# A vision-tower block on one core: ScalarE copies the first row of maxima before it splits the last norm

## The edit

ScalarE's program no longer has the split of the last batch's norm at the end of the first stage. It has it after the copies of the first batch's row of maxima.

```diff
                 take_tokens(b)
                 project_hi_again(b, batch_cols(b - 1))
-                split_high(b)
                 if b < B - 1:
+                    split_high(b)
                     take_transposed(b + 1, SEQ)
...
             act.sem_inc(exp_done, SCORE_RING)
             row_of_maxima(0)
+            split_high(B - 1)
             take_transposed(B, SEQ)
             exponentials(0, first=True)
```

## The computation

```python
h = _L0_tok_ref(x, W)                                   # rfft of patches, then @ W.T
h = concatenate([cls_tok, h], axis=1)                   # 4 x 1025 x 64
h = h + attention(layernorm(h))                         # one head of 64, bias from cosines
h = h + experts(layernorm(h))                           # top 2 of 8 experts, hidden 256, gelu

def attention(x):
    Q, K, V = x @ Wq.T + bq, x @ Wk.T + bk, x @ Wv.T + bv
    return softmax(Q @ K.T / sqrt(64) + bias) @ V
```

## The kernel as it stood

| what | value |
|---|---|
| time, median of 3 runs | 363.14 us |
| profiled execution: its own time, and its span | 357.53 us, 355.7 us |
| granted TensorE clock, mean | 0.952 |
| TensorE matmuls busy | 302.8 us (85%) |
| ScalarE busy | 206.2 us (58%) |
| VectorE busy | 158.3 us (45%) |
| GpSimd busy | 133.0 us (37%) |

### One profiled run, no edit

One profiled execution on the slowest core, in us unless ns is written; L12 is line 12 of the kernel. 1 busy time (PEld: TensorE's weight loads), 2 busy tenths in 40 slices (PEclk: granted clock), 3 DMA queues, 4 the chain that ended last, 5 costly groups with the idle time before them and its releaser, 6 DMA issues. The chain is left out here.

```text
span 355.7 us, 6488 instructions
## 1 busy us (share of the span) xinstructions
PE 302.8 (85%) x2521; PEld 146.3 (41%) x2521; DVE 158.3 (45%) x254; ACT 206.2 (58%) x239; POOL 133.0 (37%) x85
## 2 busy tenths in 40 slices
PE   2889889833999979979967869879899999999994
PEld 2644233411466446446656713333342224224223
DVE  3172577725373586297378772182303112110313
ACT  1133535848576657567676457856356765675560
POOL 1001262582276678559594512022020420222041
PEclk9999999968599889899999989998999999999999
DMA  7999900000000000000000000000001001000101
GB/s 177 294 347 297 180 23 1 2 0 0 2 2 2 1 0 0 0 0 0 0 2 3 3 0 2 0 2 0 2 0 29 2 0 31 0 0 2 30 2 29
DMA packets 17750, 13.03 MB, mean 37 GB/s; under 512 B 7712, under 2 KB 17314, under 8 KB 17728
## 3 DMA queue, kind: packets, MB, share of 16 engines
q1 hardware_dynamic: 13108, 8.27, 10.2%
q10 hardware_dynamic: 4620, 4.45, 4.5%
HBM read 11.67 MB, written 1.05 MB: 36 GB/s over the span
## 5 line engine op out<-in xcount | busy, mean ns | idle before, releaser
L1106 POOL TENSOR_TENSOR xs<-xs 128x1024 f16<-128x1024 f32 x32 | 69.5, 2188 | 26.7 <-ACT xs L573 24.1
L1122 POOL TENSOR_TENSOR xs<-xs 128x1024 f32<-128x1024 f32 x11 | 26.0, 2364 | 106.5 <-DVE xs L1003 106.5
L645 ACT ACTIVATE xs<-ps,b_sb 128x1024 f32<-128x1024 f32 x32 | 33.9, 1110 | 26.9 <-PE ps L1528 26.7
L568 ACT ACTIVATE xs<-ps 128x1024 f16<-128x1024 f32 x32 | 32.5, 1017 | 25.4 <-PE ps L1348 24.9
L1003 DVE TENSOR_TENSOR xs<-ps,xs 128x512 f32<-128x512 f32 x30 | 19.3, 685 | 58.2 <-PE ps L1545 44.3
L1525 PE MATMUL ps<-FA,WA 128*128 128x512 f16 x128 | 34.3, 389 | 2.7 <-ACT xs L645 2.7
L830 DVE TENSOR_REDUCE mpart<-ps 128x1 f32<-128x512 f32 x48 | 30.7, 683 | 10.7 <-PE ps L1320 10.2
L1152 PE MATMUL ps<-xs,G 128*64 128x512 f32 (+1 forms) x160 | 32.3, 538 | 0.9 <-DVE G L689 0.9
L573 ACT ACTIVATE xs<-ps 128x1024 f32<-128x1024 f32 x32 | 32.5, 1015 | 0.0
L1545 PE MATMUL ps<-xs,w_sb 128*64 128x512 f32 x128 | 32.3, 628 | 0.0
L1348 PE MATMUL ps<-QA,KA 128*128 (+1 forms) x64 | 21.4, 420 | 6.7 <-ACT QA L560 6.7
(11 more groups left out here) (219 smaller groups left out, 552.0 us busy)
## 6 DMA issues: line engine op xcount, KB each, us to landing
xs<-x_dram ACTq DMA_DIRECT2D x3, 1024.0 KB, 15.8
xs<-x_dram SPq DMA_DIRECT2D x3, 1024.0 KB, 19.3
w1f<-w_dram SPq DMA_DIRECT2D x2, 512.0 KB, 15.6
out_dram<-h_tok SPq DMA_DIRECT2D x3, 256.0 KB
wf_sb<-wf_dram SPq DMA_DIRECT2D x1, 630.0 KB
xs<-x_dram SPq DMA_DIRECT2D x1, 576.0 KB, 9.4
xs<-x_dram ACTq DMA_DIRECT2D x1, 576.0 KB, 10.6
KA<-ktab_dram SPq DMA_DIRECT2D x4, 128.0 KB, 11.9
```

Of the source, the lines that this page charges most:

```text
L568: nc.scalar.activation(Phi[:, t % PART_RING, :], banks(2 * (t % 2), 2), ACT.Exp).then_inc(phi_done, 1)
L645: nc.scalar.activation(hid(x), banks(2 * (x % 2), 2), ACT.Gelu, bias=b1_sb[:, n:n + 1], scale=1.0 / WSCALE).then_inc(gelu_done, 1)
L1106: nc.gpsimd.tensor_tensor(Plo[:, t % PART_RING, :], P32[:, t % P_RING, :], Phi[:, t % PART_RING, :], ALU.subtract).then_inc(plo_done, 1)
L1122: nc.gpsimd.tensor_tensor(esum, esum, eterm, ALU.add).then_inc(sum_ready, 1)
```

## Measured

Slower: a run takes 1.6% more time than it did.

The first comparison, four executions of each kernel, went against the forecast. The changed kernel took 360.97 us in the median (358.69 to 362.0), the kernel before 359.65 us (355.18 to 364.11), and the ratio is 1.0155 with a 95% interval of 1.0079 to 1.0232: slower, and the interval leaves open whether by more than 2%. The ratio leaves out executions that lie more than 1.5% above the fastest of their kernel, which took out 363.14 and 364.11 us of before and nothing of the changed kernel; the means of all four are 359.65 and 360.66 us. The four executions of the changed kernel had mean granted clocks of 0.933, 0.934, 0.934 and 0.947; the profiled one of before had 0.952. The clocks of the four executions of before are not on record.

What follows compares the result with a forecast made beforehand. TensorE was taken as busiest overall, but idle for 6.74 us at the change, until ScalarE's copy. About 2.2 us from earlier transposes plus 0.5 from the clock gave 2.7, from 357.53 to 355.0 us; range 351.5 to 361.5.

Steps and rivals of the forecast that it cites:

- ScalarE's copies fit into its wait for the norm: Before the split of batch 3's norm: ScalarE's copies of batch 0's row (1.07 us) move to 73.4 to 74.5 us.
- neither the split nor the low half suffers: Last batch's norm: ScalarE's split still starts at about 75.2 us, and VectorE's low half still ends at 76.56.
- the transposes start 2.2 us earlier: After the norm's low half: first scores move ahead, so transposes start near 76.65 us instead of 78.84.
- nearly all of the 2.2 us reaches the attention loop: From transposes to class row: one dependent chain through xT copy, projections and first exponentials passes on nearly all 2.2 us.
- the loop's first half-clock stretch might shorten: At 94 to 96 us, clock 0.50: entering earlier may save about 1 us of lost time, counted as about 0.5.
- the clock as a small term: TensorE's clock in the attention loop: counted as a gain of about 0.5 us beside 2.2 from the order.
- the 355.0 us: Whole kernel: expected time of the changed kernel, starting from the profiled execution of 357.53 us.
- The way to lose that the prediction named: Attention: earlier scores break up the work, the half clock lasts some 10 us longer, costing 5 us against 2.2 won.
- its figure of 360.5 us: Whole kernel: about 360.5 us from the profiled 357.53, if the half clock lasts longer in the attention.
- the forecast sum of 2.7: Whole kernel: about 2.2 us from earlier transposes plus 0.5 from the clock, under one per cent.

Runs made afterwards that it cites:

- the two later comparisons: Changed kernel, unaltered, beside the kernel before: six executions, mean 359.06 us, against 29 at 361.96; then 18, mean 357.74 us, against 19 at 360.18.
- the first trace: First profiled execution of the changed kernel, to set against the profiled kernel before: 360.12 us at mean clock 0.933, against 357.53 us at 0.952.

## Looking back

### Why the prediction was wrong on the measured time

The main cause of the measured outcome, 1.55% slower in the first four executions of each kernel, is the clock that TensorE was granted in the executions that were compared, not the new order. The kernel before takes 354.05 to 365.53 us without any edit, and its time goes with its mean clock: correlation -0.92 over 48 executions, from 354.05 to 355.34 us at 0.959 to 363.05 to 363.63 us at 0.922. The 1.55% sets two executions of before that had come out well (355.18 and 356.17 us) against four of the changed kernel at clocks of 0.933 to 0.947. The clocks of those two are not on record; among the 48, such times go with 0.949 to 0.959. The other two of before, 363.14 and 364.11 us, do not enter the ratio; over all four of each the means are 360.66 and 359.65 us, only 0.3% apart. Over all runs, 28 executions of the changed kernel have a mean of 358.44 us and 52 of before 361.13: 2.69 us less, interval 1.15 to 4.26, or a ratio of 0.9926 (0.9881 to 0.9969). The medians are 359.9 and 362.35 us. In each of the two later comparisons, made on one chip each, the changed kernel has the lower mean, by 2.9 and 2.4 us. A straight-line fit of time on mean clock, with an offset for the changed kernel, over the 76 executions whose clock is known (28 and 48) gives 2.6 us for each 0.01 of clock and 1.7 us less for the changed kernel at an equal clock (standard error 0.3).

Point by point:

- That ScalarE's copies fit into its wait for the norm, and neither the split nor the low half suffers, held. In the first trace the copies ran from 73.24 to 74.31 us, the split started at 75.03.
- That the transposes start 2.2 us earlier because the first scores no longer stand before them held: counted from the row of maxima in PSUM, 2.21 us in the first trace and as much in three more.
- That nearly all of the 2.2 us reaches the attention loop did not hold: 1.49 us did in the first trace, 1.24 to 1.79 in the others. The prediction left the clock out of this stretch. The next score matmuls and the projections came so early that more of them ran at the half clock, which cost 0.39 and 0.35 us in the first trace. With the clock held up by extra matmuls, 1.43 us at the transposes became 1.42 at the loop.
- That the loop's first half-clock stretch might shorten, for about half a microsecond, came out in that trace: the lead grew from 1.69 to 2.25 us between 87 and 109 us.
- The step that failed is the clock as a small term, and with it the 355.0 us worked out from one profiled execution at 357.53. The prediction looked at the clock only in the loop's first stretch and gave it a gain of some 0.5 us. In the first trace later stretches at about two thirds of the clock (110 to 120, 170 to 180 and 210 to 220 us) cost 1.7, 2.5 and 1.4 us. And the profiled execution of before, at a clock of 0.952, was a good one, 4.8 us under the median of 52.
- The way to lose that the prediction named, a longer half clock in the attention, is what that trace shows in part; one of its three slow stretches lies behind the attention. That its figure of 360.5 us (357.53 less 2.2 plus 5 is 360.3) comes close to the 360.12 us of the trace is luck: it took the new order to be the cause, and the means of 28 and 52 executions exclude that the new order costs time in the mean. Of four traces of the changed kernel two had all three slow stretches, one had the full clock in 210 to 220 us and one in 110 to 120. With TensorE held back to its old entry into the loop, the kernel lost time at 170 us all the same. What makes the clock fall in just these stretches is open.
- That the means of all runs lie 2.69 us apart, as the forecast sum of 2.7 had it, is luck too: the sum counted 2.2 us from the order, of which 1.2 to 1.8 reach the loop, and the interval of that difference is 1.15 to 4.26 us.

The gain itself was tested with the clock held at 0.98 to 1.00 by extra matmuls at TensorE's waits: the new order was then 0.92 us faster (0.13 to 1.74) in ten executions of each, and its transposes came 1.43 us earlier. The gain is smaller there because the four score matmuls that it takes out of the transposes' way last 0.86 us at the full clock and 1.66 at the half. Of the 2.69 us between the means, 1.7 stand at an equal clock; the other 1.0 us goes with a mean clock of 0.941 against 0.937 (the latter over the 48 executions whose clock is known), and whether the new order brings that about or the draw did is open.

One kernel's slow stretches do not lie in the same places in every execution: the clock in 110 to 120 us was 0.66 in three traces of the changed kernel and 1.00 in a fourth. The Trainium skill, "TensorE: Matmul & The Clock Gate", section "What's actually happening", says that the window in which the chip judges TensorE's activity is "free-running — it doesn't reset when your kernel starts". The traces agree in so far as they differ in this way; that the position of that window is what differs was not tried.

### What to carry to other kernels

Before a change of 1% is judged, see how far executions of one unaltered kernel spread, and set time against the mean granted clock: here one kernel covers 11 us, and four executions of each gave the wrong sign where 28 and 52 show a gain of 2.7 us. A copy that sits behind another engine's late result, and that TensorE waits for, is worth moving ahead of it when its own input is long there. A single trace can show that a dependence got shorter; where TensorE's clock falls again and again behind it, the total of that trace doesn't show what the change is worth.

### What the runs showed of the hardware

- The clock, not the work, makes most of the spread of one kernel: 354.05 us and 365.53 us with the same instructions, at mean clocks of 0.959 and 0.925.
- A busy share near full doesn't mean full clock. In 110 to 120 us of the changed kernel TensorE was busy for 9.79 of 10 us at a clock of 0.66; with the extra matmuls, in the old order, it was busy for 9.61 of 10 us in that stretch at 1.00. The fall began inside sixteen matmuls with one row at the end of a batch, which took 2.71 us; in the kernel before the same sixteen ran at the full clock and took 1.99.
- Keeping the clock up with extra matmuls was no bargain: it rose to 0.98 or more, and the kernel took 364.75 us in the old order where it takes 361.13 without.
